# Ten fillers, one transfer of the tokens, an earlier third projection and more copies on DVE at the start of an eight-core transformer kernel

## The chip, the cores and the metric

The kernel runs on the 8 cores of one Trainium2 chip. Every core computes half of the 512 tokens of one of four sequences and shares nothing with the others while it runs. The metric is the device time of the slowest core in microseconds (us). Five engines of a core work in order, each through its own list of instructions: PE multiplies matrices, DVE and ACT work on what PE leaves in PSUM, POOL works in SBUF, and SP issues transfers. They wait for each other on semaphores.

## What is computed

Two layers, each an attention and a feed-forward part, each followed by a layer norm. The change touches only the first attention, which is cut down here from the reference:

```python
q = (x @ Wq).reshape(B, T, 2 * H, D).transpose(0, 2, 1, 3) * scaling
kv = x @ Wkv
k, v = jnp.split(kv, 2, axis=-1)
dots = jnp.einsum('bhqd,bhkd->bhqk', q, k)
attn_w = jax.nn.softmax(dots, axis=-1)
attn_w = attn_w.reshape(B, H, 2, T, T)
attn_w = attn_w[:, :, 0] - lam * attn_w[:, :, 1]
attn = jnp.einsum('bhqk,bhkd->bhqd', attn_w, v)
attn = gamma * (attn / (rms + EPS)) * (1.0 - LAMBDA_INIT)
x = _layernorm(x + attn @ Wout)
```

There are 8 heads, and each head's weights are the difference of two softmaxes over 512 keys. All arithmetic is float32; where float16 is used, a value is split into a high and a low half.

## The kernel before, in words

**Groups and tiles.** The 8 heads form four groups of two. For each group PE projects the tokens into queries and keys (`project`, `("qk", g)`, line 381, two float32 matmuls of 512 columns). ACT writes the high halves (`high_qk`, line 547) and DVE the low halves (`low_qk`, line 643); transfers then copy the halves into `q_stack` and `k_stack` (lines 288 and 273), six per group. The values are projected in two pieces (`("v", 0)` and `("v", 1)`, line 385) and copied out by ACT (line 552). A group has 8 tiles, so there are 32: tile n is one head and 128 queries, with both of its softmaxes.

**One tile.** PE computes two blocks of scores (line 394). DVE takes their row maxima (line 649) and ACT the exponentials (lines 562 and 563). For every pair of tiles DVE works out the factor that weighs the second softmax (`ratio`, lines 656 and 661). The two are then joined: by POOL for three tiles in four (lines 324 and 326, the first 28 tiles), by DVE for the others (line 668). PE turns the joined tile (line 406) into PSUM bank 6, ACT or DVE copies it out (`take`, lines 265 and 263), and PE multiplies it with the values (line 418).

**What sets the order.** Each engine's list is written out by step n. In step n PE issues the scores of tile n+2, turns tile n-4, and may add a projection (`A.extra`) or fillers (matmuls on a constant, line 425); DVE's step holds the copy of tile n-4 where that is its own, then the ratio (odd n), the maxima of tile n+2, a join, and the low halves of a projection. ACT's step holds exponentials, then a projection's high halves, then the copy of tile n-4. POOL runs through its joins, and after two of every three of them does one step of `Cutter`, which splits weights for later stages (lines 155, 158 and 161). The exponentials of tile n wait until tile n-6 is turned.

**Waits around the change.** The first group's projection waits for the tokens and its weights, the second for `w_in`, that is for all other weights of the stage. The first turned tile waits until the low halves of all four groups are done (`lo_done`), since the last projections use the same bank. Tiles 3, 11, 19, 27 and 30 are copied by DVE, all others by ACT.

Of the kernel before, what the change touches and what calls it, by code (L numbers as in the profile page):

```python
# [25 lines left out]
S = 512  # L26
# [54 lines left out]
class Plan0:  # L81
# [4 lines left out]
    def __init__(self):  # L86
        self.G, self.N = HP, 8 * HP

        self.pooled = [n for n in range(self.N - self.LAST) if n % 4]
        self.others = [n for n in range(self.N) if n not in self.pooled]  # L90

        self.dve_takes = [n for n in range(self.N - self.LAST) if n % 8 == 3] + [self.N - 2]

        self.square_steps = [8 * (g + 2) + self.TURN + 1 for g in range(self.EARLY)]
        self.first = [("qk", 0), ("qk", 1), ("v", 0)]
        self.extra = {-1: ("v", 1), 0: ("qk", 2), 2: ("qk", 3)}

        self.order = list(self.first)
        for n in range(-self.LEAD, self.N):
            if n + self.LEAD < self.N:  # L100
                self.order.append(("sc", n + self.LEAD))
        self.place = {use: i for i, use in enumerate(self.order)}
# [105 lines left out]
def layer0_attention(nc, M):  # L208
# [10 lines left out]
    w_first, w_in, x_in, small_in, out_in = sem("w_first"), sem("w_in"), sem("x_in"), sem("small_in"), sem("out_in")  # L219
# [15 lines left out]
    var, std, x1 = sem("var"), sem("std"), sem("x1")  # L235
# [45 lines left out]
    def sync(sp):  # L281
        def load(g):

            heads = slice(4 * g, 4 * g + 4)
            for dst, k, rows_ in ((M.Qs, 0, (0, 1)), (M.Ks, 1, (0, 2))):
                sp.wait_ge(hi_done, 2 * g + k + 1)
                for r in rows_:
                    sp.dma_start(dst[r:SROWS:3, heads, :], M.qk[g][:, 0, k, :]).then_inc(stack_in[g], 16)
            if g:
                for k in range(2):  # L290
                    load_low(sp, g, k)

        for half in range(2):
            cols = slice(half * S // 2, (half + 1) * S // 2)
            sp.dma_start(M.xT[:, cols], M.I["xT"][:, cols]).then_inc(x_in, 16)
        sp.dma_start(M.Wqk[:, 1:4], M.I["Wqk"][:, 1:4]).then_inc(w_in, 16)
        for dst, src in ((M.Wv[:], M.I["Wv"]), (M.ident[:], M.I["ident"])):
            sp.dma_start(dst, src).then_inc(w_in, 16)
        sp.dma_start(M.lam[:], M.I["lam"].rearrange("(o k) d -> o k d", o=1).broadcast_to([P, 4, DH0])).then_inc(small_in, 16)
        sp.dma_start(M.eps[:], M.I["eps"]).then_inc(small_in, 16)  # L300
        load(0)
        load_chunks(sp, M, 0, 2)
        load(1)
        load_chunks(sp, M, 2, NSTAGE)
        for dst, src in ((M.Wout[:], M.I["Wout"].rearrange("(h p) n -> p h n", p=P)), (M.gam0[:], M.I["gamma0"]),
                         (M.x[:], M.I["x"].rearrange("(t p) d -> p t d", p=P)), (M.headmean[:], M.I["headmean"])):
            sp.dma_start(dst, src).then_inc(out_in, 16)
        load(2)
        load_chunks(sp, M, NSTAGE, NSTAGE + 2)
        load(3)  # L310
        load_chunks(sp, M, NSTAGE + 2, NSTAGE + 6)

        sp.wait_ge(scored, N)
        M.load_next(sp)
        load_chunks(sp, M, NSTAGE + 6, M.cuts[0] // 3 + NSTAGE)
# [40 lines left out]
    def tensor(pe):  # L356
        def slot(use):
            if use in A.place:
                last = A.last_user(use)
            else:  # L360
                last = {("v", 1): None, ("qk", 2): ("v", 1), ("qk", 3): ("qk", 2)}[use]
            if last is not None:
                if last[0] == "sc":
                    pe.wait_ge(exp_done, last[1] + 1)
                elif last[0] == "qk":
                    pe.wait_ge(lo_done, 2 * (last[1] + 1))
                else:
                    pe.wait_ge(v_out, last[1] + 1)
            return A.bank(use)

        def project(use):
            bank = slot(use)
            if use[0] == "qk":
                g = use[1]
                if g == 0:
                    pe.wait_ge(x_in, 16 * 2)
                    pe.wait_ge(w_first, 16)
                elif g == 1:
                    pe.wait_ge(w_in, 16 * 3)
                for k in range(2):  # L380
                    pe.matmul(PS[:, bank + k, :], M.Wqk[:, g, k, :], M.xT[:], start=True, stop=True).then_inc(qk_ready, 1)  # L381
            else:
                for i in range(2):
                    t = (2 * use[1] + i) * P
                    mm = pe.matmul(PS[:, bank + i, :], M.xT[:, t:t + P], M.Wv[:], start=True, stop=True)
                mm.then_inc(v_ready, 1)
# [1127 lines left out]
def build(nc, I, out):  # L1514
    M = Memory()
    M.I, M.out = I, out
    with ExitStack() as ctx:
        def sb(name, shape, dt=F32):
# [7 lines left out]

        M.cuts = (3 * 10, 3 * 12, 3 * 15)

        M.fill = dict(start=6, tile=2, norm=16, x1=4, process=4, agg=4, norm2=11, xnT=4, compare=2, acts3=2, parts=2, ffn_end=20,
                      l1_start=6, l1_max=3, l1_divide=5, l1_norm=13)  # L1530
        M.masked, M.counted = (ctx.enter_context(nc.semaphore(n)) for n in ("masked", "counted"))
        M.rows_out, M.picked, M.turns = (ctx.enter_context(nc.semaphore(n)) for n in ("rows_out", "picked", "turns"))
# [219 lines left out]
```

## Time and profile before

| | before |
|---|---|
| median of 3 runs | 258.56 us (257.83 to 260.67) |
| profiled execution, its own time | 256.84 us |
| its span on the slowest core (core 4) | 255.2 us |
| spans of the 8 cores | 251.9 to 255.2 us |
| PE / DVE / ACT / POOL busy, core 4 | 82% / 63% / 53% / 50% |

The profile is that of one execution; its time holds 1.6 us more than the span of its slowest core. "Busy" is the share of the span in which an engine worked; an engine's idle time matters only where another waits for what it does next. All stamps are microseconds from the start of a core's span.

### The profile page before, as it was taken

What the parts mean: (1) busy time and instruction counts of PE and PEld (TensorE: products, weight loads), DVE (VectorE), ACT (ScalarE), POOL (GpSimd) and SP (SyncE); (2) the same over time, 40 slices, a digit from 0 to 9 for tenths busy, and PEclk for the clock granted to TensorE, in tenths of its full rate; (3) what the DMA queues carried; (4) which work ended last, traced back from release to release, by engine and by line L of the source; (5) the groups of instructions that cost most, each with busy time, mean ns of one, the idle gap of its engine ahead of it and who ended that gap; (6) DMA issues with size and microseconds to landing.
All of it is one profiled execution on the core that took longest, in us unless ns stands there. A gap on an engine that the chain in (4) does not pass through costs nothing.

```text
span 255.2 us, 4921 instructions; the slowest of 8 cores (251.9 to 255.2 us)
## 1 busy us (share of the span) xinstructions
PE 209.5 (82%) x1443; PEld 110.4 (43%) x1443; DVE 161.5 (63%) x324; ACT 135.9 (53%) x305; POOL 127.7 (50%) x159
## 2 busy tenths in 40 slices
PE   4966698898897798898986779698999888858971
PEld 1422244333343456745532335353233334647971
DVE  0278658898858772733906368444987603399994
ACT  2268389989959932067005030221066774596870
POOL 1037749999989728204046640002076793164660
PEclk9998789999889999999999956999999999999998
DMA  5599801010101599900002220002010000000000
GB/s 129 153 220 254 229 25 44 1 41 1 44 0 41 96 317 237 205 13 1 4 0 57 67 85 0 0 3 93 0 33 12 3 1 3 0 0 3 4 3 21
DMA packets 18170, 15.57 MB, mean 61 GB/s; under 512 B 2880, under 2 KB 15040, under 8 KB 18144
## 3 DMA queue, kind: packets, MB, share of 16 engines
q1 hardware_dynamic: 17664, 14.73, 23.4%
q10 hardware_dynamic: 432, 0.39, 0.5%
q8 instruction: 12, 0.20, 0.3%
q14 instruction: 14, 0.11, 0.2%
q0 software_dynamic: 48, 0.13, 0.1%
HBM read 11.38 MB, written 0.13 MB: 45 GB/s over the span
## 4 chain that ended last, share of the span: by engine, by line
PE 46%; DVE 16%; issue 15%; POOL 9%; ACT 7%; DMA 4%; POOLq 1%; DVEq 1%; SPq 1%; ACTq 0%
PE PS L425 5%; PE PS L823 4%; PE PS L381 4%; PE PS L1152 3%; PE PS L1133 3%; POOL exp_ring L324 3%; DVE turned L1237 3%; PE PS L406 3%; POOL exp_ring L326 2%; PE PS L418 2%; PE PS L394 2%; PE PS L1106 2%; DMA x_transposed<-in_xT 2%; PE PS L198 1%; ACT exp_ring L562 1%
## 5 line engine op out<-in xcount | busy, mean ns | idle before, releaser
L649 DVE TENSOR_REDUCE neg_max<-PS 128x2 f32<-128x1024 f32 x32 | 37.9, 1213 | 3.2 <-PE PS L394 3.0
L326 POOL TENSOR_TENSOR exp_ring<-exp_ring 128x512 f32<-128x512 f32 x21 | 28.3, 1346 | 3.1
L425 PE MATMUL PS<-warm 128*128 128x512 f16 x94 | 26.6, 399 | 1.9 <-DVE warm L672 1.9
L1211 ACT ACTIVATE exp_ring<-PS 128x512 f32<-128x512 f32 x32 | 17.2, 605 | 17.7 <-PE PS L1133 17.5
L406 PE MATMUL PS<-ident,exp_ring 128*128 128x128 f32 x128 | 21.2, 291 | 5.4 <-POOL exp_ring L326 3.0
L1404 POOL TENSOR_TENSOR turned<-exp_ring 128x512 f32<-128x512 f32 x14 | 16.4, 1176 | 16.9 <-ACT exp_ring L1368 14.6
L394 PE MATMUL PS<-k_stack,q_stack 96*128 96x512 f16 x64 | 19.5, 394 | 5.5 <-ACT exp_ring L563 4.3
L562 ACT ACTIVATE exp_ring<-PS,neg_max 128x512 f32<-128x512 f32 x32 | 22.5, 703 | 2.4 <-DVE neg_max L649 2.2
L823 PE MATMUL PS<-warm 128*128 128x512 f16 x79 | 23.6, 424 | 0.0
L406 PEld LDWEIGHTS PS<-ident,exp_ring 128*128 128x128 f32 x128 | 15.3, 149 | 17.9 <-issue 16.6
L1237 DVE TENSOR_REDUCE turned<-PS 128x2 f32<-128x1024 f32 x16 | 18.8, 1221 | 6.7 <-PE PS L1113 6.7
L563 ACT ACTIVATE exp_ring<-PS,neg_max 128x512 f32<-128x512 f32 x32 | 22.6, 706 | 0.0
L265 ACT ACTIVATE turned<-PS 128x512 f32<-128x512 f32 x27 | 16.5, 613 | 11.0 <-PE PS L406 11.0
L161 POOL TENSOR_TENSOR expert_halves<-w_stage,expert_halves 128x512 f16<-128x512 f32 x18 | 21.4, 1190 | 1.9
L324 POOL TENSOR_SCALAR exp_ring<-exp_ring,cc 128x512 f32<-128x512 f32 x21 | 15.0, 713 | 7.0 <-DVE cc L661 7.0
L1339 PE MATMUL PS<-expert_halves,exp_ring 128*128 128x128 f16 x72 | 12.9, 219 | 4.8 <-DVE exp_ring L1471 4.8
L1471 DVE TENSOR_TENSOR exp_ring<-turned,exp_ring 128x512 f16<-128x512 f32 x18 | 15.7, 896 | 0.2 <-DVE turned L1423 0.2
L381 PE MATMUL PS<-x_transposed,Wqk 128*128 128x512 f32 x16 | 11.3, 859 | 5.1 <-DVE o_squared L643 2.2
L198 PEld LDWEIGHTS PS<-ones,turned 128*128 128x128 f16 x144 | 8.7, 101 | 14.7 <-issue 9.4
L394 PEld LDWEIGHTS PS<-k_stack,q_stack 96*128 96x128 f16 x64 | 4.8, 100 | 23.1 <-issue 22.2
L418 PE MATMUL PS<-turned,V 128*64 128x512 f32 x48 | 13.8, 652 | 1.0 <-DVE rms L697 1.0
L1081 POOL TENSOR_SCALAR turned<-qk_parts,q_stack 128x256 f16<-128x256 f16 x16 | 7.4, 479 | 13.8 <-DVE qk_parts L1243 13.8
(232 smaller groups left out, 466.3 us busy)
## 6 DMA issues: line engine op xcount, KB each, us to landing
w_stage<-in_fcT SPq DMA_DIRECT2D x8, 256.0 KB, 3.3
k_stack<-in_piwT SPq DMA_DIRECT2D x1, 2048.0 KB, 10.5
w_stage<-in_prT SPq DMA_DIRECT2D x8, 256.0 KB, 3.6
k_stack<-qk_parts SPq DMA_DIRECT2D x7, 128.0 KB, 2.7
q_stack<-o_squared SPq DMA_DIRECT2D x6, 128.0 KB, 3.2
k_stack<-o_squared SPq DMA_DIRECT2D x6, 128.0 KB, 3.2
q_stack<-qk_parts SPq DMA_DIRECT2D x5, 128.0 KB, 4.6
w_stage<-in_patT SPq DMA_DIRECT2D x2, 256.0 KB, 4.8
```

The source lines that it names most:

```text
L161: nc.gpsimd.tensor_tensor(lo, w, hi, ALU.subtract).then_inc(M.cut, 1)
L324: nc.gpsimd.tensor_scalar(c, c, M.cc[:, n % 8:n % 8 + 1], 1.0, ALU.mult, ALU.mult).then_inc(weighed, 1)
L326: nc.gpsimd.tensor_tensor(a, a, c, ALU.add).then_inc(joined[1], 1)
L381: pe.matmul(PS[:, bank + k, :], M.Wqk[:, g, k, :], M.xT[:], start=True, stop=True).then_inc(qk_ready, 1)
L394: mm = pe.matmul(PS[:, bank + half, :], stack(M.Qs, g, 2 * j + half)[:, qt * P:(qt + 1) * P], stack(M.Ks, g, 2 * j + half), start=True, st ...
L406: mm = pe.transpose(PS[:, 6, kt * P:(kt + 1) * P], M.Pr[:, 2 * n % PRING, kt * P:(kt + 1) * P], M.ident[:])
L425: pe.matmul(PS[:, 7, :], M.warm[:, 0:P], M.warm[:], start=True, stop=True)
L562: nc.scalar.activation(out[0], PS[:, bank, :], ACT.Exp, bias=neg[0], accum_out=M.s1[:, qt, 2 * g + j:2 * g + j + 1])
L563: nc.scalar.activation(out[1], PS[:, bank + 1, :], ACT.Exp, bias=neg[1], accum_out=M.s2[:, n % 8:n % 8 + 1]).then_inc(exp_done, 1)
L649: nc.vector.tensor_reduce(M.nm0[:, n % 4, :], PS[:, bank:bank + 2, :], AX.X, ALU.max, negate=True).then_inc(maxed, 1)
L823: pe.matmul(PS[:, bank, :], M.warm[:, 0:P], M.warm[:], start=True, stop=True)
L1237: nc.vector.tensor_reduce(cols, PS[:, bank:bank + 2, :], AX.X, ALU.max, negate=True).then_inc(freed, 1)
```

## The change

Four edits in the first attention. Ten fillers run ahead of the first projection instead of six. The transposed tokens come in one transfer of 256 KB, where two of 128 KB each carried half of the columns. The third group's projection moves from step 0 to a place ahead of the first piece of the values, and the fourth group's from step 2 to step 1; the waits for the shared banks 6 and 7 follow the new order. Tiles 7, 15 and 23 are copied by DVE instead of ACT.

```diff
-        self.dve_takes = [n for n in range(self.N - self.LAST) if n % 8 == 3] + [self.N - 2]
+        self.dve_takes = [n for n in range(self.N - self.LAST) if n % 4 == 3] + [self.N - 2]
...
-        self.first = [("qk", 0), ("qk", 1), ("v", 0)]
-        self.extra = {-1: ("v", 1), 0: ("qk", 2), 2: ("qk", 3)}
-
-        self.order = list(self.first)
+        self.first = [("qk", 0), ("qk", 1), ("qk", 2), ("v", 0)]
+        self.extra = {-1: ("v", 1), 1: ("qk", 3)}
+
+        self.order = [use for use in self.first if use != ("qk", 2)]
...
-        for half in range(2):
-            cols = slice(half * S // 2, (half + 1) * S // 2)
-            sp.dma_start(M.xT[:, cols], M.I["xT"][:, cols]).then_inc(x_in, 16)
+        sp.dma_start(M.xT[:], M.I["xT"]).then_inc(x_in, 16)
...
-                last = {("v", 1): None, ("qk", 2): ("v", 1), ("qk", 3): ("qk", 2)}[use]
+                last = {("qk", 2): None, ("v", 1): ("qk", 2), ("qk", 3): ("v", 1)}[use]
...
-                    pe.wait_ge(x_in, 16 * 2)
+                    pe.wait_ge(x_in, 16)
...
-        M.fill = dict(start=6, tile=2, norm=16, x1=4, process=4, agg=4, norm2=11, xnT=4, compare=2, acts3=2, parts=2, ffn_end=20,
+        M.fill = dict(start=10, tile=2, norm=16, x1=4, process=4, agg=4, norm2=11, xnT=4, compare=2, acts3=2, parts=2, ffn_end=20,
```

How this stands on the engines (the line numbers of the changed kernel are lower by two). On PE, from the program's start to the first turned tile, `x_transposed` with `Wqk` is a group's projection, with `Wv` the values, `k_stack` with `q_stack` a tile's scores, and `ident` with `exp_ring` a turned tile. Before:

```order
L425 MATMUL PS<-warm 128x512 x6
L381 MATMUL PS<-x_transposed,Wqk 128x512 x4
L385 MATMUL PS<-Wv,x_transposed 128x512 x2
L394 MATMUL PS<-k_stack,q_stack 128x512 x4
L385 MATMUL PS<-Wv,x_transposed 128x512 x2
L394 MATMUL PS<-k_stack,q_stack 128x512 x2
L381 MATMUL PS<-x_transposed,Wqk 128x512 x2
L394 MATMUL PS<-k_stack,q_stack 128x512 x4
L381 MATMUL PS<-x_transposed,Wqk 128x512 x2
L394 MATMUL PS<-k_stack,q_stack 128x512 x4
L406 MATMUL PS<-ident,exp_ring 128x128 x4
```

On PE, the same stretch in the changed kernel:

```order
L423 MATMUL PS<-warm 128x512 x10
L379 MATMUL PS<-x_transposed,Wqk 128x512 x6
L383 MATMUL PS<-Wv,x_transposed 128x512 x2
L392 MATMUL PS<-k_stack,q_stack 128x512 x4
L383 MATMUL PS<-Wv,x_transposed 128x512 x2
L392 MATMUL PS<-k_stack,q_stack 128x512 x4
L379 MATMUL PS<-x_transposed,Wqk 128x512 x2
L392 MATMUL PS<-k_stack,q_stack 128x512 x6
L404 MATMUL PS<-ident,exp_ring 128x128 x4
```

Three projections now stand ahead of the first scores, and one instead of two stands between the scores of the first tiles and the first turned tile.

On DVE, steps 1 to 3, from the first ratio (its last row is the one with `cc`) to the second; `o_squared` is where the halves of groups 2 and 3 lie, `neg_max0` the maxima. Before:

```order
L661 SCALAR_TENSOR_TENSOR cc<-s1,nlam,s2 128x2
L649 TENSOR_REDUCE neg_max0<-PS 128x2
L643 SCALAR_TENSOR_TENSOR o_squared<-PS,o_squared 128x512 x2
L649 TENSOR_REDUCE neg_max0<-PS 128x2
L668 SCALAR_TENSOR_TENSOR exp_ring<-exp_ring,cc 128x512
L656 RECIPROCAL s2<-s2 128x2
```

On DVE, the same steps in the changed kernel:

```order
L659 SCALAR_TENSOR_TENSOR cc<-s1,nlam,s2 128x2
L647 TENSOR_REDUCE neg_max0<-PS 128x2 x2
L666 SCALAR_TENSOR_TENSOR exp_ring<-exp_ring,cc 128x512
L641 SCALAR_TENSOR_TENSOR o_squared<-PS,o_squared 128x512 x2
L654 RECIPROCAL s2<-s2 128x2
```

The third group's low halves have left this stretch (they now follow those of groups 0 and 1, ahead of all maxima), and the fourth group's have come into it, behind the join of tile 0.

On DVE, steps 10 and 11, from the join of tile 8 to the maxima of step 11. Before:

```order
L668 SCALAR_TENSOR_TENSOR exp_ring<-exp_ring,cc 128x512
L656 RECIPROCAL s2<-s2 128x2
L661 SCALAR_TENSOR_TENSOR cc<-s1,nlam,s2 128x2
L649 TENSOR_REDUCE neg_max0<-PS 128x2 x2
L656 RECIPROCAL s2<-s2 128x2
```

On DVE, the same steps in the changed kernel:

```order
L666 SCALAR_TENSOR_TENSOR exp_ring<-exp_ring,cc 128x512
L263 COPY turned<-PS 128x4x128
L654 RECIPROCAL s2<-s2 128x2
L659 SCALAR_TENSOR_TENSOR cc<-s1,nlam,s2 128x2
L647 TENSOR_REDUCE neg_max0<-PS 128x2 x2
```

The copy of tile 7 (`turned`) now stands ahead of the ratio of tiles 10 and 11; those of tiles 15 and 23 stand ahead of the ratios of steps 19 and 27.

## Rows read from the trace of the kernel before

**Rows 1.** Spans and granted clock of cores 2 and 4.

```profile
core 2: 253.9 us, clock 0.957
...
core 4: 255.2 us, clock 0.955
```

**Rows 2.** Core 4 by stretches: length, busy us of PE, PEld, DVE, ACT, POOL; PEclk, DMA, GB/s.

```profile
60.00:65.00 5.00, 3.93 (x23) 2.00 (x22) 4.45 (x6) 5.00 (x15) 4.85 (x6) 1.00 0.04 4
```

**Rows 3.** Core 4, timeline of the start: start, length, engine, line, operation, [idle before <-releaser].

```profile
1.87 2.72 PE L425 MATMUL PS<-warm 128*128 128x512 f16 x6 [1.87 <-DVE warm L672]
...
6.09 5.85 PE L381 MATMUL PS<-x_transposed,Wqk 128*128 128x512 f32 x8 [1.50 <-DMA x_transposed<-in_xT]
...
10.61 1.20 SPq L288 DMA_DIRECT2D k_stack<-qk_parts  x2
...
14.79 1.02 PE L394 MATMUL PS<-k_stack,q_stack 96*128 96x512 f16 x4 [1.14 <-DMA k_stack<-qk_parts]
```

**Rows 4.** Core 3, timeline of the start.

```profile
4.46 2.69 PE L381 MATMUL PS<-x_transposed,Wqk 128*128 128x512 f32 x4
...
9.56 3.55 PE L381 MATMUL PS<-x_transposed,Wqk 128*128 128x512 f32 x4 [2.41 <-DMA ident<-in_ident]
```

**Rows 5.** Core 2, timeline of the start.

```profile
7.75 0.60 ACT L547 ACTIVATE qk_parts<-PS 128x512 f16<-128x512 f32 x1 [0.26 <-PE PS L381]
...
8.99 1.19 SPq L288 DMA_DIRECT2D k_stack<-qk_parts  x2
9.05 1.95 PE L381 MATMUL PS<-x_transposed,Wqk 128*128 128x512 f32 x4 [1.41 <-DMA ident<-in_ident]
...
10.85 1.88 PE L385 MATMUL PS<-Wv,x_transposed 128*128 128x512 f32 x4
...
14.64 1.02 PE L394 MATMUL PS<-k_stack,q_stack 96*128 96x512 f16 x4 [1.91 <-DMA k_stack<-qk_parts]
```

**Rows 6.** Core 4, timeline between the first scores and the third ratio.

```profile
19.32 1.96 PE L381 MATMUL PS<-x_transposed,Wqk 128*128 128x512 f32 x4 [1.35 <-ACT V L552]
...
24.38 3.52 PE L381 MATMUL PS<-x_transposed,Wqk 128*128 128x512 f32 x4 [2.24 <-DVE o_squared L643]
...
31.00 1.09 PE L406 MATMUL PS<-ident,exp_ring 128*128 128x128 f32 x4 [2.24 <-DVE o_squared L643]
...
34.64 0.17 DVE L656 RECIPROCAL s<-s 128x2 f32<-128x2 f32 x1 [2.65 <-ACT exp_ring L563]
```

**Rows 7.** Core 4, POOL's timeline: joins of tiles 2, 3, 5 and 6, one Cutter step.

```profile
26.61 0.69 POOL L324 TENSOR_SCALAR exp_ring<-exp_ring,cc 128x512 f32<-128x512 f32 x1 [1.95 <-DVE cc L661]
...
30.12 1.27 POOL L326 TENSOR_TENSOR exp_ring<-exp_ring 128x512 f32<-128x512 f32 x1
35.32 0.69 POOL L324 TENSOR_SCALAR exp_ring<-exp_ring,cc 128x512 f32<-128x512 f32 x1 [3.93 <-DVE cc L661]
...
37.39 1.69 POOL L161 TENSOR_TENSOR expert_halves<-w_stage,expert_halves 128x512 f16<-128x512 f32 x1
39.28 0.69 POOL L324 TENSOR_SCALAR exp_ring<-exp_ring,cc 128x512 f32<-128x512 f32 x1 [0.19 <-DVE cc L661]
```

**Rows 8.** Core 2, POOL's timeline: joins of tiles 2 and 6.

```profile
26.46 0.69 POOL L324 TENSOR_SCALAR exp_ring<-exp_ring,cc 128x512 f32<-128x512 f32 x1 [2.63 <-DVE cc L661]
...
37.09 0.69 POOL L324 TENSOR_SCALAR exp_ring<-exp_ring,cc 128x512 f32<-128x512 f32 x1 [0.19 <-DVE cc L661]
```

**Rows 9.** Cores 4 and 2, PE's timeline: the first turn of the normed tokens.

```profile
110.35 0.71 PE L511 MATMUL PS<-ident,x_tokens 128*128 128x128 f32 x4
...
107.29 0.71 PE L511 MATMUL PS<-ident,x_tokens 128*128 128x128 f32 x4
```

**Rows 10.** Core 4, timeline around DVE's copy of tile 19.

```profile
72.17 0.62 POOL L158 TENSOR_SCALAR w_stage<-w_stage 128x512 f32<-128x512 f32 x1
72.24 0.69 DVE L263 COPY turned<-PS 128x512 f32<-128x512 f32 x1 [2.02 <-PE PS L406]
...
73.56 0.70 POOL L324 TENSOR_SCALAR exp_ring<-exp_ring,cc 128x512 f32<-128x512 f32 x1 [0.77 <-DVE cc L661]
```

## The prediction

> **What bounds the kernel now.** I read the spans of all cores first, then the chain of waits, then the timeline of the start on several cores, then POOL's timeline. The time is that of the slowest core, core 4, but core 2 needs longer behind the first attention [rows 1, 9]: from the first turn of the normed tokens to the end it is 253.9 - 107.29 = 146.6 us there and 255.2 - 110.35 = 144.85 us on core 4. A gain in the first attention is therefore capped by core 2, and I follow both.
>
> In the body of the attention POOL sets the pace: 4.85 of 5 us busy, with ACT at 5.00 and DVE at 4.45 close behind [rows 2]. POOL's joins then follow each other without waits, so what POOL has lost by the join of tile 6 stays lost: from there to the turn of the normed tokens it is 110.35 - 39.28 = 71.07 us on core 4 and 107.29 - 37.09 = 70.20 on core 2 [rows 7 to 9]. So I split the span into four pieces: the first scores, from there to the join of tile 6, 70.20 to the normed tokens, and 146.6 to the end.
>
> Before the join of tile 6, POOL waits. On core 4 it stands 3.93 us ahead of the join of tile 5, for a ratio [rows 7]. That ratio waits 2.65 us for exponentials; they wait behind ACT's copy of the first turned tile; and PE turns that tile at 31.00, after 2.24 us of waiting for DVE's low halves of the fourth projection [rows 6]. The fourth projection itself began only at 24.38, 2.24 us late for the low halves of the third, and ran at half speed (3.52 us, against 1.96 for the third). The reader is to see one chain: two projections in series between the first scores and the first turned tile.
>
> **The start (fillers, transfer, third projection ahead).** Six fillers take 2.72 us [rows 3], 0.45 each, so ten end at 1.87 + 4.5 = 6.4. Core 4 now starts its first projection at 6.09, when the tokens land, after 1.50 us of idling, and the first eight passes take 5.85 us; four take 1.95 at the 2.4 GHz level (core 2 [rows 5]) and 3.55 at the 1.2 GHz level (core 3 [rows 4]), so more than half of the eight ran at the lower one. On core 3 the tokens came while PE was still busy with fillers: its first four passes took 2.69 us from 4.46 [rows 4], so the level rose to 2.4 GHz within them, where PE had worked without a gap since 1.87. I read from this that ten fillers bring PE to the full level by 6.4. The first projection then takes 1.95 us and ends at 8.35. Half a microsecond less issue for the tokens (one issue in place of two) hides behind the fillers: I cost it at nothing, and if the tokens came after 6.4 it would be paid one for one.
>
> The second projection waits for the other weights, which on cores 2 and 3 let it start at 9.05 and 9.56 [rows 4, 5]. This wait is now the next in line. Idle there is 0.7 to 1.2 us; 1.41 us of it left core 2 at the full level, 2.41 us cost core 3 the level. Then PE does two projections and the first values: 1.80 + 1.80 + 1.88 = 5.5 us (the distances in rows 5), so it is free for scores at 14.5 on core 2, 15.0 on core 3.
>
> The stacks of the first group set the other limit. SP issues the keys' copies 1.24 us after ACT's second eviction begins [rows 5], here at 8.4 + 1.24 = 9.65. From that issue to the first scores it took 4.18 us on core 4 [rows 3] and 5.65 on core 2 [rows 5], where the six copies are bunched as they will be now. That gives 13.8 to 15.3. I take **14.5**, where both limits meet, against 14.79 on core 4 and 14.64 on core 2 now: the moved projection fills PE's wait for the stacks (1.14 and 1.91 us, rows 3 and 5), and the start as a whole gains next to nothing.
>
> **From the first scores to the join of tile 6.** To the join of tile 2 it is 11.82 us on both cores now [rows 3, 5, 7, 8]. DVE, which ends that stretch, has one pair of low halves in it before and after, so I keep 11.8 (11.1 if the maxima of tile 3, no longer behind the third projection on PE, come 0.7 sooner). Behind it the first turned tile waits only for the fourth projection's low halves, which now stand ahead of the second ratio. On core 4 the third ratio came 34.64 - 31.00 = 3.64 us after the first turn; POOL's own work from the join of tile 2 through that of tile 3 is 31.39 - 26.61 = 4.8 us [rows 7]. So the ratio is there first, and the 3.93 us go: tile 5 follows at 4.8. Tile 6 follows after join and Cutter step, 39.08 - 35.32 = 3.75 us (3.3 if the Cutter step is not stretched). The sum is 11.8 + 4.8 + 3.75 = **20.35**, against 24.49 on core 4 and 22.45 on core 2. What is late next is POOL itself.
>
> **DVE's three more copies.** Each takes 0.69 us of DVE [rows 10] and saves ACT about as much; ACT is not the bound, so its relief counts nothing. Each stands ahead of a ratio for which POOL waits later. The existing copies show the price: 0.19 us of waiting at tile 6 [rows 7], 0.77 at tile 22 on core 4 [rows 10], where PE was slow. I take 0.1 each, **0.3** together, bounds 0 and 3 x 0.77 = 2.3. Beside the copy at 72.24 POOL's Cutter step kept 0.62 us [rows 10], so the copy does not hold POOL up. The Trainium skill (SBUF — State Buffer, Who interferes with whom) says that copies can enter a mode that takes the port pair DVE shares with GpSimd, and that the later of two instructions then waits for the whole of the earlier. By it up to 3 x 0.69 = 2.1 us would come on top; in this case's rows the copy, whose source is PSUM, does not do it.
>
> **The sum.** Core 2: 14.5 + 20.35 + 70.20 + 0.3 + 146.6 = 251.95. Core 4: 14.5 + 20.35 + 70.20 + 0.3 + 144.85 = 250.2. Slowest 251.95 against 255.2: 3.25 us less, or 253.6 against the profiled execution's 256.84. The median of the runs shown is 258.56; less the same 3.25 it is **255.3 us**.
>
> **Rivals.**
> - *The stacks land early too* (first scores at 13.8, tile 2 after 11.1, step 3.3): 1.85 us less, 253.4. For it: core 4's 4.18 us; against it: the bunched copies of core 2.
> - *DVE becomes the bound* with its copies, 2.3 instead of 0.3: 257.3. For it: DVE at 4.45 of 5; against: the wait at tile 6 is 0.19. The port rule would land in the same place.
> - *The fillers do not do what they are for*: the level is still low at 6.4. Four passes take 3.55 [rows 4], the first projection ends at 9.95, SP's keys go at 11.2, the first scores come at 15.5: 1.0 us more, 256.3.
> - *The weights come late*, and the projections now ahead of the scores pay for it: slower. If PE idles 2.4 us behind the first projection, that is, if the weights land after 10.75, it falls to the low level as core 3 did: 10.8 + 3.55 + 1.80 + 1.88 = 18.0 for the first scores, and with core 2's present 22.45 behind them, nothing given back, 18.0 + 22.45 + 70.20 + 146.6 = 257.25, or 260.6. For it: the same weights stand on the same queue, and three transfers share it. Against: 9.05 to 9.56 today.
>
> **Chances.** Forecast 0.6, stacks early 0.1, DVE bound 0.12, fillers without effect 0.08, weights late 0.1. About 1%, 2.6 us, is what a measurement of this kernel can tell from no change; the forecast lies only 0.7 us beyond it, so I give 0.5 of its 0.6 to faster. Faster: 0.5 + 0.1 = 0.6; same: 0.1 + 0.12 + 0.08 = 0.3; slower 0.1. The range runs from the early stacks with all cores at core 4's shorter end (253.4 less part of 1.75, 252.4) to the copies' full price with stacks at 15.3 (255.3 + 2.0 + 0.8, near 257.9).
>
> **What would show it.** In the changed profile: fillers until 6.4 and the first projection in about 2 us; the second projection released by a weight's transfer at 9 to 9.6; first scores at 14.5; no wait over 0.5 us on POOL ahead of the join of tile 5; tile 6 some 20.4 us after the first scores; the same 70 us behind it. It is wrong if POOL waits for a ratio at tiles 10, 18 and 26 (DVE's copies), if PE's passes ahead of the scores take 0.86 us each, or if the stretch behind the normed tokens changes by more than the 2 us by which cores now differ.

## The result, and the profile after

| | before | changed |
|---|---|---|
| first measurement, four runs each | 259.0 us (257.8 to 260.7) | 264.7 us (264.1 to 267.1) |
| ratio, 95% interval | | 1.023, 1.015 to 1.032 |
| span of the slowest core, profiled run | 255.2 us | 262.2 us |
| changed kernel again: chips 4, 4, 15 and 2 | 258.8 to 261.1 us | 253.9, 254.9, 254.1, 254.5 us |
| changed kernel again: chip 14 | 259.1 us | 264.2 us |

The forecast of 255.3 us missed the first measurement by 9.4 us and on the wrong side. The kernel before, too, has runs in which two or more cores have a mean granted clock under 0.88 (17 of the 64 that stand beside the later runs, at 266.8 to 275.0 us); the medians count such runs, the ratios leave them out.

The first view of the changed kernel is that of all its cores, with their spans and mean granted clock, against 0.957 and 0.955 before [rows 1].

```profile
core 0: 260.8 us, clock 0.851
core 3: 262.2 us, clock 0.848
core 7: 262.0 us, clock 0.846
die 0 (median of its cores): 261.3 us, clock 0.848
die 1 (median of its cores): 260.7 us, clock 0.853
```

All eight cores lost a tenth of their clock. The page's row of the granted clock, in forty slices of 6.55 us, shows where, and the row of the chain that ended last shows what it did to the bound (PE had 46% of the chain before and POOL 9%).

```profile
PEclk9987588888888885788888855789999999999998
...
PE 60%; DVE 15%; issue 10%; ACT 7%; DMA 3%; POOL 1%; POOLq 1%; DVEq 1%; SPq 0%; ACTq 0%
```

From the third slice to the 27th the row reads 8, broken by lower falls. Stretches of core 3 give the value (columns: stretch, length, busy of PE, PEld, DVE, ACT, POOL, then the granted clock, DMA share, GB/s).

```profile
8.00:11.00 3.00, 3.00 (x9) 1.33 (x8) 1.38 (x2) 1.19 (x2) 0.00 (x0) 1.00 0.36 75
...
15.00:16.00 1.00, 1.00 (x5) 0.56 (x3) 0.63 (x1) 0.38 (x2) 0.84 (x2) 0.81 0.93 289
100.00:106.00 6.00, 6.00 (x30) 6.00 (x29) 1.48 (x4) 0.18 (x1) 1.16 (x1) 0.50 0.78 217
108.00:118.00 10.00, 9.94 (x44) 4.72 (x44) 4.23 (x18) 4.44 (x10) 0.74 (x2) 0.81 0.01 2
```

The row reads 1.00 to 12 or 14 us, then on every core 0.81 to about 174 us, broken by shorter stretches at 0.50, 100 to 106 us among them. Its first microseconds need care: core 3's fillers take 0.44 us each, where fillers at the full level take 0.21, so PE came to the full level only behind them (at 7.4 us, where the trace's clock record begins). No core of the profiled run before showed 0.81 anywhere. The timelines of core 3, PE's and then POOL's with the joins of tiles 2, 5, 6 and 27, and the line of the first turn of the normed tokens show that what was planned took place up to the join of tile 6 (start, length, engine, line, operation, idle before and its releaser).

```profile
1.87 4.43 PE L423 MATMUL PS<-warm 128*128 128x512 f16 x10 [1.87 <-DVE warm L670]
6.44 5.86 PE L379 MATMUL PS<-x_transposed,Wqk 128*128 128x512 f32 x12
12.13 2.03 PE L383 MATMUL PS<-Wv,x_transposed 128*128 128x512 f32 x4
14.58 1.21 PE L392 MATMUL PS<-k_stack,q_stack 96*128 96x512 f16 x4 [0.41 <-DMA k_stack<-qk_parts]
```

```profile
26.18 0.69 POOL L322 TENSOR_SCALAR exp_ring<-exp_ring,cc 128x512 f32<-128x512 f32 x1 [2.32 <-DVE cc L659]
...
31.13 0.69 POOL L322 TENSOR_SCALAR exp_ring<-exp_ring,cc 128x512 f32<-128x512 f32 x1 [0.19 <-DVE cc L659]
...
35.09 0.69 POOL L322 TENSOR_SCALAR exp_ring<-exp_ring,cc 128x512 f32<-128x512 f32 x1 [0.19 <-DVE cc L659]
...
81.19 0.69 POOL L322 TENSOR_SCALAR exp_ring<-exp_ring,cc 128x512 f32<-128x512 f32 x1
```

```profile
L509 PE MATMUL PS<-ident,x_tokens x4: 306/306/306, 112.8 to 113.2; 128*128 128x128 f32 x4
```

The 3.93 us that POOL stood ahead of the join of tile 5 [rows 7] are 0.19, and tile 6 is joined at 35.09 instead of 39.28 on core 4. But the normed tokens are turned at 112.8 instead of 107.3 to 110.4 [rows 9]: the 4 us are lost again, and 2 to 5 more, between the join of tile 6 and that turn. Nearly all of this lies behind POOL's last join, that of tile 27, where POOL has nothing left to join and PE is the bound: 112.8 - 81.2 = 31.6 us, where core 2 took 107.29 - 82.42 = 24.9 before the change.

```profile
82.42 0.69 POOL L324 TENSOR_SCALAR exp_ring<-exp_ring,cc 128x512 f32<-128x512 f32 x1
```

### The profile page after: what moved, and what is told of

Same layout as the page of the kernel before. It is cut to its first block, busy times and chain, and to the rows that moved or that the text cites. A ratio compares the mean times of both kernels' runs of the same rounds, so it can differ in the third digit from the quotient of the medians.

```text
span 262.0 us, 4929 instructions; the slowest of 8 cores (260.3 to 262.2 us)
## 1 busy us (share of the span) xinstructions
PE 229.0 (87%) x1447; PEld 120.4 (46%) x1447; DVE 162.8 (62%) x327; ACT 134.5 (51%) x302; POOL 127.9 (49%) x159
## 4 chain that ended last, share of the span: by engine, by line
PE 60%; DVE 15%; issue 10%; ACT 7%; DMA 3%; POOL 1%; POOLq 1%; DVEq 1%; SPq 0%; ACTq 0%
PE PS L423 7%; PE PS L416 6%; PE PS L821 5%; PE PS L404 5%; PE PS L392 4%; PE PS L1150 3%; PE PS L1131 3%; DVE neg_max L647 3%; DVE turned L1235 3%; PE PS L453 2%; PE PS L379 2%; ACT exp_ring L560 2%; DMA Wqk<-in_Wqk 2%; PE PS L1104 2%; ACT exp_ring L561 2%
## 5 line engine op out<-in xcount | busy, mean ns | idle before, releaser
L423 PE MATMUL PS<-warm 128*128 128x512 f16 x98 | 32.9, 461 | 1.9 <-DVE warm L670 1.9
L324 POOL TENSOR_TENSOR exp_ring<-exp_ring 128x512 f32<-128x512 f32 x21 | 27.7, 1318 | 3.1
L821 PE MATMUL PS<-warm 128*128 128x512 f16 x79 | 26.4, 464 | 0.0
L392 PE MATMUL PS<-k_stack,q_stack 96*128 96x512 f16 x64 | 22.8, 452 | 4.1 <-ACT exp_ring L561 3.6
L404 PE MATMUL PS<-ident,exp_ring 128*128 128x128 f32 x128 | 23.6, 316 | 1.6 <-ACT turned L265 0.9
L404 PEld LDWEIGHTS PS<-ident,exp_ring 128*128 128x128 f32 x128 | 17.1, 159 | 16.0 <-issue 15.2
L161 POOL TENSOR_TENSOR expert_halves<-w_stage,expert_halves 128x512 f16<-128x512 f32 x18 | 22.0, 1220 | 1.9
L265 ACT ACTIVATE turned<-PS 128x512 f32<-128x512 f32 x24 | 14.4, 600 | 12.7 <-PE PS L404 12.7
L322 POOL TENSOR_SCALAR exp_ring<-exp_ring,cc 128x512 f32<-128x512 f32 x21 | 14.5, 690 | 4.1 <-DVE cc L659 4.1
L416 PE MATMUL PS<-turned,V 128*64 128x512 f32 x48 | 15.4, 722 | 1.3 <-DVE rms L695 1.3
L198 PEld LDWEIGHTS PS<-ones,turned 128*128 128x128 f16 x144 | 9.4, 106 | 14.7 <-issue 14.4
L158 POOL TENSOR_SCALAR w_stage<-w_stage 128x512 f32<-128x512 f32 x20 | 12.6, 628 | 2.4 <-POOL expert_halves L155 2.0
```

The lines of the kernel that those rows point to most:

```text
L161: nc.gpsimd.tensor_tensor(lo, w, hi, ALU.subtract).then_inc(M.cut, 1)
L324: nc.gpsimd.tensor_tensor(a, a, c, ALU.add).then_inc(joined[1], 1)
L392: mm = pe.matmul(PS[:, bank + half, :], stack(M.Qs, g, 2 * j + half)[:, qt * P:(qt + 1) * P], stack(M.Ks, g, 2 * j + half), start=True, st ...
L404: mm = pe.transpose(PS[:, 6, kt * P:(kt + 1) * P], M.Pr[:, 2 * n % PRING, kt * P:(kt + 1) * P], M.ident[:])
L416: mm = pe.matmul(PS[DV0 * j:DV0 * (j + 1), 7, :], M.V[:, kt, P * g + DV0 * j:P * g + DV0 * (j + 1)], M.turned[:, g % 2, j, kt, :], start=( ...
L423: pe.matmul(PS[:, 7, :], M.warm[:, 0:P], M.warm[:], start=True, stop=True)
```

## The experiments

Two theories stood at the start. **Burst**: closing PE's gaps at the start (ten fillers, the moved projection) makes a stretch of work on all eight cores to which 0.81 is granted. Its forms differ in what counts: the four fillers, the moved projection, both, the length, or the numbers that the fillers multiply. **Chip**: the same kernel is granted 0.81 on one chip (or in its state at the hour) and not on another. Every run states its chip; that of the first measurement is not on record.

### Which part brings 0.81: four variants on chip 2

`a_six`, the changed kernel with six fillers:

```diff
-M.fill = dict(start=10,
+M.fill = dict(start=6,
```

> The changed kernel with six fillers at the start again; one transfer of the tokens, the moved projection and the added copies stay. Theory F (the four added fillers make PE's stretch before the first scores full at 2.4 GHz, and the granted clock of 0.81 from about 12 us on all eight cores follows from that): no core shows 0.81, the first tile of normed tokens is turned within 106 to 111 us as before the change, and the time is 254 to 259 us. Theory M (the moved projection alone is enough, since it fills PE's wait for the stacks): 0.81 stands on all cores from about 13 to 16 us, and the time is 262 to 266 us. Theory N (0.81 has nothing to do with the start): 0.81 again and 262 to 266 us here and in the three runs beside it.

`b_ten`, the kernel before with ten:

```diff
-M.fill = dict(start=6,
+M.fill = dict(start=10,
```

> The kernel before with ten fillers at the start in place of six, nothing else. Theory F: the first projections run at the full level, 1.95 us instead of 3.55, and 0.81 comes on all cores at 12 to 15 us; 261 to 265 us. Theory M: no 0.81, since PE still waits for the stacks; the first projections cheaper, 257 to 259 us. A third theory, B (it takes both: ten fillers and the moved projection, an unbroken stretch of matmuls from 1.9 to 14 us): no 0.81 here and none with six fillers and the moved projection either; 256 to 259 us in both.

`b_early`, the kernel before with the moved projection alone:

```diff
-self.first = [("qk", 0), ("qk", 1), ("v", 0)]
+self.first = [("qk", 0), ("qk", 1), ("qk", 2), ("v", 0)]
```

> The kernel before with the third group's projection ahead of the first values, as in the change; six fillers, two transfers of the tokens and the copies as before. Theory M: 0.81 on all cores from 13 to 16 us and 262 to 266 us. Theories F and B: no 0.81, the join of tile 6 about 2 us earlier than before the change, 255 to 259 us.

`a_zero`, the changed kernel with fillers of zeros:

```diff
-nc.vector.memset(M.warm[:], 1.0)
+nc.vector.memset(M.warm[:], 0.0)
```

> The changed kernel with the constant that the fillers multiply set to 0 in place of 1, everywhere in the kernel; the fillers' number, size and place stay. If what the matmuls multiply counts for the lower level (theory F in the form that the added fillers draw the current): the first projections still run at 1.95 us, but no 0.81 follows, and the time is 252 to 257 us. If only that PE is busy counts, 0.81 stands from 12 to 14 us on all cores as in the changed kernel and the time is 262 to 266 us. If fillers of zeros do not raise the level at all, the first projections take 3.5 us again and the time is that of the kernel without them, 258 us or more.

| run | us | ratio to before, 95% interval |
|---|---|---|
| a_six | 254.9 | 0.984, 0.975 to 0.992 |
| b_ten | 261.7 | 0.998, 0.991 to 1.005 |
| b_early | 255.3 | 0.986, 0.980 to 0.993 |
| a_zero | 255.2 | 0.986, 0.979 to 0.993 |

No profiled run of the four shows 0.81. The median of `b_ten` counts four of its ten runs, at 265.8 to 272.3 us, in which two cores have a mean clock of 0.85 to 0.86; so do four of the 13 of the kernel before beside it, and none of the twelve of the other three. Two readings: the moved projection alone makes the gain, and ten fillers alone make none. PE then stands 2.49 us ahead of the first scores for the stacks and 2.24 us ahead of the fourth projection and of the first turned tile, as before the change; here core 0 of `b_ten`:

```profile
14.19 1.02 PE L394 MATMUL PS<-k_stack,q_stack 96*128 96x512 f16 x4 [2.49 <-DMA k_stack<-qk_parts]
...
23.78 3.56 PE L381 MATMUL PS<-x_transposed,Wqk 128*128 128x512 f32 x4 [2.24 <-DVE o_squared L643]
...
30.45 1.08 PE L406 MATMUL PS<-ident,exp_ring 128*128 128x128 f32 x4 [2.24 <-DVE o_squared L643]
```

Also, `a_six` is `b_early` with the one transfer and DVE's copies added, and they differ by 0.4 us: those two edits have no price that shows. On 0.81 the set proved less than it seemed, since the changed kernel itself had not yet run on this chip.

### The changed kernel on a second chip (chip 4)

`again` has no edit. `b_ten_early` is the kernel before with both edits of `b_ten` and `b_early`; `a_eight` has `start=8`; `a_half` lets the first attention's fillers multiply half of the rows:

```diff
-pe.matmul(PS[:, 7, :], M.warm[:, 0:P], M.warm[:], start=True, stop=True)
+pe.matmul(PS[:, 7, :], M.warm[0:64, 0:P], M.warm[0:64, :], start=True, stop=True)
```

> The changed kernel itself, word for word, on the same chip and beside the next three. If the lower level belongs to the kernel: 0.81 on all eight cores from 12 to 14 us, 262 to 267 us. If it belonged to the chip or the hour of the first measurement: no 0.81 and 253 to 257 us, as with six fillers or with fillers of zeros.

> The kernel before with ten fillers and the moved projection together; two transfers of the tokens and DVE's copies as before the change. Theory D (ten fillers of ones and no gap of PE behind the projections are enough, and the other two edits have no part in it): 0.81 on all cores from 12 to 16 us and 261 to 266 us. Theory E (the transfer in one piece, which starts all projections at once, or DVE's added copies have a part in it): no 0.81 on most cores and 253 to 257 us.

> The changed kernel with eight fillers, half of the way from six (254.9 us, no 0.81) to ten (264.7 us, 0.81 on all cores). If the fall comes once the stretch of full level before the first scores is long enough, eight stand near the edge: some cores with 0.81 and a time between, 255 to 264 us, not the same from run to run. If only the unbroken ten do it: no 0.81 and 253 to 256 us, the best of the series.

> The changed kernel with ten fillers that multiply 64 of the 128 rows (in the first attention alone); number, length and place stay. With zeros in all rows there was no 0.81. If what the fillers switch counts, half of it lies between: 0.81 on fewer cores or later, or none, 253 to 262 us. If zeros were special in another way and any fillers of ones do it: 0.81 on all cores at 12 to 14 us and 262 to 267 us.

| run | us | ratio to before, 95% interval |
|---|---|---|
| again | 253.9 | 0.975, 0.965 to 0.985 |
| b_ten_early | 254.2 | 0.980, 0.973 to 0.986 |
| a_eight | 255.5 | 0.981, 0.973 to 0.990 |
| a_half | 275.5 | 1.060, 1.051 to 1.069 |

`again` overturned the notion that 0.81 belongs to the changed kernel: the same program, word for word, is 2.5% faster than before here, with no 0.81. What the variants of the first set lacked need not be what kept them at the full level. `b_ten_early` within 0.3 us of `again` says once more that the transfer and the copies have no price that shows. One of the five runs of `a_eight` was like the first measurement on half of the chip: 265.06 us, with cores 0 to 3 at mean clocks of 0.85 to 0.87 and the other four at 0.96 to 0.99.

`a_half` shows no 0.81 either and is some 21 us slower by another fall. Core 1, columns as above:

```profile
8.00:24.00 16.00, 15.05 (x34) 5.80 (x32) 10.43 (x16) 9.66 (x20) 4.91 (x7) 1.00 0.79 191
26.00:56.00 30.00, 29.09 (x83) 11.88 (x84) 20.87 (x30) 19.95 (x54) 21.83 (x23) 0.51 0.32 77
```

With the half fillers between the tiles PE is busy nearly all of the 30 us and is granted 0.51; six cores of eight are like that (0.50 to 0.52), and cores 2 and 6 are granted 0.94. With fillers of zeros over all rows (`a_zero`) the same stretch is granted 0.92 to 1.00 on all eight cores. So fillers of zeros over all rows held the level, and fillers over 64 rows held it on two cores alone.

### Does the chip decide, or chance (chip 4 again)

Both kernels unchanged from above, in five rounds.

> The changed kernel itself once more, in five rounds, on whatever chip is free. It took 264.1 to 267.1 us with 0.81 on all eight cores in the four runs of the first measurement, and 252.4 to 256.7 without it in the four of the second, on another chip. If the chip decides: all runs of this chip alike, either 262 to 267 us with a mean granted clock of 0.84 to 0.86 on every core, or 252 to 257 us with 0.95 to 0.98. If it is chance from run to run: both kinds among the runs of one chip.

> The changed kernel with fillers that multiply zeros, on the same chip as the run beside it. Where the changed kernel shows 0.81 on this chip: if what the fillers multiply counts for it, none here and 252 to 257 us; if it does not, 262 to 267 us here too. Where the changed kernel shows no 0.81: 252 to 257 us for both, and the question stays as it was.

`again_2` took 254.9 us (252.6 to 256.4 in seven runs, 0.983, 0.977 to 0.989), `zero_2` 255.2 us (0.988, 0.982 to 0.993). None of the changed kernel's eleven runs on chip 4 was of the kind of the first measurement, and zeros gain nothing where ones do no harm. Three of the eleven runs of the kernel before beside them did have two or four cores at mean clocks of 0.81 to 0.86 (268.1 to 275.0 us), so on this chip both kinds occur.

### Length of the burst (chip 15)

`thirty` and `thirty_zero` are `again` and `a_zero` with

```diff
-M.fill = dict(start=10,
+M.fill = dict(start=30,
```

> The changed kernel once more, to stand beside the next three on one chip. Chip 4 gave it 252.4 to 256.7 us in eleven runs, the first measurement 264.1 to 267.1 in four. If a chip (or its state at the hour) decides whether this burst of work is granted 0.81, all runs here are of the one kind or all of the other, never half and half: 262 to 267 us, or 252 to 257 us.

> The changed kernel with six fillers at the start, beside it. Where the changed kernel shows 0.81 here: 253 to 257 us if the four added fillers make the difference, 262 to 266 us if the moved projection alone is enough. Where the changed kernel shows none: 253 to 257 us, no more than 1 us from it.

> The changed kernel with thirty fillers of ones at the start: twenty more at 0.21 us each, so the first projection starts 4.3 us later and the stretch without a gap is 4.3 us longer on every core. Theory L (a long enough unbroken stretch of full level, on all cores at once, brings 0.81 on any chip; the chips differ only in how much they bear): 0.81 on the cores from some 12 to 18 us, and 268 to 274 us. Theory C (the chip or its state decides, not the length): no 0.81 and only the 4.3 us of the fillers, 257 to 260 us.

> The same with zeros in the fillers: same number, length and place. Theory L in the form that the numbers multiplied count: no 0.81, 257 to 261 us. In the form that being busy counts: 0.81 as with thirty fillers of ones, 268 to 274 us. Theory C: 257 to 261 us, like the one with ones.

| run | us | ratio to before, 95% interval |
|---|---|---|
| again_3 | 254.1 | 0.980, 0.966 to 0.993 |
| six_2 | 255.6 | 0.984, 0.975 to 0.992 |
| thirty | 259.0 | 0.996, 0.993 to 1.000 |
| thirty_zero | 259.5 | 0.997, 0.993 to 1.000 |

Core 0 of `thirty` works without a gap from 1.9 to 18 us, and the row reads 1.00 all along:

```profile
2.00:10.00 8.00, 8.00 (x25) 2.94 (x24) 0.00 (x0) 1.30 (x2) 0.00 (x0) 1.00 0.83 148
10.00:18.00 8.00, 8.00 (x23) 3.48 (x21) 3.28 (x6) 3.26 (x6) 0.00 (x0) 1.00 0.44 114
```

Its fillers pass at the lower rate until about 8 us, so the burst at the full level is some 10 us long; in the first measurement it was 5 to 9 us from the rise to 0.81. `thirty` costs the 4.3 us of its twenty fillers, and a little more. Length by itself does not bring 0.81 on this chip; theory L fell. In four of the ten runs of `thirty_zero` (265.9 to 267.8 us) two cores have mean clocks of 0.85 to 0.87, as in six of the 19 of the kernel before beside it (two or four cores), so these falls do not tell the kernels apart. In `six_2` cores 6 and 7 alone came to 0.81, not at the start but at 168 us, and stayed there to about 252.

### The fall at the start, short (chip 2)

> The changed kernel on whatever chip is free, again beside a second kernel. Three chips have given it 252.4 to 256.7 us in fifteen runs without 0.81 from the start; the first measurement gave 264.1 to 267.1 with it. A fourth chip like those three: 252 to 257 us. The conditions of the first measurement: 262 to 267 us in every run, with a mean granted clock of 0.84 to 0.86 on all eight cores.

> The changed kernel with six fillers at the start, beside it. If the changed kernel shows 0.81 from 12 us here: 253 to 257 us if the four added fillers bring it, 262 to 267 us if the moved projection does. If it shows none: 253 to 257 us, within 1 us of the changed kernel.

The fifteen runs that the expectation of `again_4` counts were on two chips, 4 and 15, and this is again chip 2. `again_4` and `six_3` took 254.5 us (0.983, 0.975 to 0.991) and 254.8 us (0.985, 0.977 to 0.992). By their times both are the usual kind. But the profiled run of `again_4` shows what `again` had not: cores 0 to 3 are granted 0.81 from about 14 us on, as in the first measurement, and the level comes back. Core 0:

```profile
8.00:12.00 4.00, 4.00 (x11) 1.85 (x10) 2.36 (x5) 2.27 (x5) 0.00 (x0) 1.00 0.96 211
...
14.00:20.00 6.00, 5.77 (x15) 1.87 (x13) 4.85 (x8) 5.10 (x15) 4.93 (x7) 0.81 1.08 239
20.00:26.00 6.00, 3.55 (x17) 1.61 (x16) 5.83 (x9) 4.74 (x13) 3.38 (x5) 0.81 0.99 215
...
40.00:80.00 40.00, 33.52 (x179) 15.92 (x178) 35.22 (x52) 35.08 (x94) 37.93 (x41) 1.00 0.15 42
```

The 0.81 of `again_4` ends at 23 to 29 us; cores 1 to 3 are then at 0.50, and all four are at the full level by 31 us, not by 24 as the expectation of `again_5` has it. In `six_3` cores 0 to 5 show it, so it comes with six fillers as well: the four added ones are not needed for the fall. Nor does the core that falls need a burst of its own: core 3 of `six_3` stood 2.84 us ahead of its first projection, then took 8.76 us for the twelve passes that take 5.86 above, and at 13 us, still among them, it was granted 0.81. What the two kernels share is the moved projection; the profiled runs of the kernel before and of `b_ten`, without it, show none. The prices differ by how long the fall lasts: 10 to 15 us in `again_4`, 5 to 17 us in `six_3`, and then nothing in the time; in the first measurement 160 us, and 10 us.

### The fall at the start, long (chip 14)

> The changed kernel a last time. The run before it showed that on the second chip the first four cores can be granted 0.81 from some 13 us on and are at the full level again by 24 us, at 254.6 us. If the fall at the start is common and only its length differs: 0.81 on some cores between 11 and 24 us, 252 to 257 us. If it holds on as in the first measurement: all eight cores at 0.81 to about 170 us, 262 to 267 us.

> The changed kernel with fillers of zeros beside it. If what the fillers multiply decides whether 0.81 comes at the start: none before 24 us on any core here, where the run beside it shows some; 252 to 257 us. If it comes here too on as many cores, the projections and values bring it and the fillers do not; the same time.

`again_5` took 264.2 us in five runs (263.0 to 265.7; no interval is given for it) and `zero_3` 264.6 us in four (264.4 to 269.3; 1.026, 1.015 to 1.038), beside 259.1 us before. The first measurement is back, and fillers of zeros do not avoid it: the form of the theory in which the numbers in the fillers count is out.

The profiled run of `again_5` is the best evidence of the study, since the two halves of the chip part in one and the same execution:

```profile
core 1: 261.4 us, clock 0.847
core 2: 260.7 us, clock 0.846
...
core 5: 248.7 us, clock 0.963
core 6: 249.5 us, clock 0.961
```

Stretches of core 1, then of core 5: up to 12 us they work alike, then one is granted 0.81 and the other 1.00.

```profile
2.00:8.00 6.00, 6.00 (x14) 2.41 (x13) 0.00 (x0) 1.84 (x3) 0.00 (x0) 1.00 0.82 195
...
14.00:20.00 6.00, 5.77 (x15) 2.24 (x14) 4.45 (x7) 5.10 (x12) 4.68 (x6) 0.81 1.03 234
...
35.00:80.00 45.00, 41.60 (x193) 19.47 (x192) 39.09 (x54) 37.92 (x101) 42.11 (x45) 0.81 0.09 25
...
99.00:106.00 7.00, 7.00 (x35) 7.00 (x36) 1.49 (x4) 0.18 (x1) 1.32 (x2) 0.52 0.76 182
```

```profile
2.00:8.00 6.00, 5.64 (x15) 2.16 (x14) 0.64 (x1) 2.39 (x4) 0.00 (x0) 1.00 0.74 194
...
14.00:20.00 6.00, 5.15 (x15) 1.62 (x13) 4.59 (x8) 5.35 (x16) 4.68 (x7) 1.00 0.89 224
...
35.00:80.00 45.00, 38.39 (x202) 18.20 (x200) 39.46 (x58) 39.88 (x108) 42.45 (x45) 0.99 0.13 41
...
99.00:106.00 7.00, 6.80 (x36) 3.35 (x36) 4.12 (x19) 2.52 (x5) 0.00 (x0) 1.00 0.27 75
```

The groups of PE from 26 to 100 us, for core 1 and then core 5, give the price of one pass (busy, mean ns of one, idle before):

```profile
L404 PE MATMUL PS<-ident,exp_ring 128*128 128x128 f32 x125 | 23.0, 315 | 1.0 <-ACT turned L265 0.9
L392 PE MATMUL PS<-k_stack,q_stack 96*128 96x512 f16 x50 | 18.1, 450 | 2.3 <-ACT exp_ring L561 2.1
L416 PE MATMUL PS<-turned,V 128*64 128x512 f32 x48 | 15.4, 722 | 1.3 <-DVE rms L695 1.3
```

```profile
L404 PE MATMUL PS<-ident,exp_ring 128*128 128x128 f32 x120 | 19.5, 287 | 5.3 <-POOL exp_ring L324 3.6 <-DVE turned L263 1.4 <-issue 0.2
L392 PE MATMUL PS<-k_stack,q_stack 96*128 96x512 f16 x48 | 14.8, 390 | 3.6 <-ACT exp_ring L561 3.6
L416 PE MATMUL PS<-turned,V 128*64 128x512 f32 x48 | 12.9, 616 | 1.0 <-DVE rms L695 1.0
```

And the timelines of the two cores: join of tile 6, join of tile 27, an output projection, first turn of the normed tokens.

```profile
34.33 0.69 POOL L322 TENSOR_SCALAR exp_ring<-exp_ring,cc 128x512 f32<-128x512 f32 x1 [0.19 <-DVE cc L659]
...
80.42 0.70 POOL L322 TENSOR_SCALAR exp_ring<-exp_ring,cc 128x512 f32<-128x512 f32 x1
...
101.39 3.76 PE L453 MATMUL PS<-Wout,o 128*128 128x128 f32 x16
...
112.05 0.70 PE L509 MATMUL PS<-ident,x_tokens 128*128 128x128 f32 x4
```

```profile
32.63 0.69 POOL L322 TENSOR_SCALAR exp_ring<-exp_ring,cc 128x512 f32<-128x512 f32 x1 [0.19 <-DVE cc L659]
...
78.15 0.69 POOL L322 TENSOR_SCALAR exp_ring<-exp_ring,cc 128x512 f32<-128x512 f32 x1
...
94.65 2.03 PE L453 MATMUL PS<-Wout,o 128*128 128x128 f32 x16
...
103.04 0.71 PE L509 MATMUL PS<-ident,x_tokens 128*128 128x128 f32 x4
```

The body, from the join of tile 6 to that of tile 27, takes 46.1 us against 45.5: passes 10 to 17% longer fill idle time of PE, since POOL sets the pace there (42.1 of 45 us busy). On core 5 the turns (L404) stand idle 3.6 us for POOL's joins; on core 1 that wait is gone. Behind the join of tile 27 POOL's cover ends: 31.6 us against 24.9. Had the clock alone gone from 1.00 to 0.8125, 24.9 would be 30.6; the rest goes with the fall to 0.50 from 99 to 106 us, in which the output projection takes 3.76 us instead of 2.03. From the normed tokens to the end it is 149.3 us against 145.7. Together with the 1.7 us by which core 1 came later to tile 6 this is 1.7 + 0.6 + 6.7 + 3.7 = 12.7, the difference of the spans.

**What the runs settle, and what they don't.** The time of the first measurement comes from the granted clock, at 0.81 over the whole first attention; the paired cores of `again_5` show that. Where that long fall is absent the change gains 3.9 to 7.2 us at the median, 1.7 to 2.5% by the ratios, on three chips and nineteen runs. The numbers in the fillers don't decide, nor the length of the burst where it was tried, and the four added fillers are not needed for a short fall. That the change brings the fall is not shown. For it: on chip 14 all nine runs of the changed kernel and of its form with zeros had a mean clock under 0.87 on four cores or more, and of the seven of the kernel before beside them one had four such cores and one had two. Against it: on chips 2, 4 and 15 the kernel before had such cores, two or four of them, in 15 of 57 runs, and the changed kernel in none of 19. So the fall is a state that either kernel can meet, and the change may do no more than meet it on more cores on some chips.

The record also lets the two kernels be compared at a like clock, core by core. On cores with a mean clock of 0.84 to 0.86 the span is 259.6 to 264.1 us with the change (56 cores, median 261.4) and 263.0 to 268.5 before it (31 cores, 266.4). On cores at 0.94 or more the medians are 249.7 and 254.4 us. The change is thus worth 4.7 to 5.0 us at either clock, and the first measurement set a changed kernel with the fall beside a kernel before that, by its times of 257.8 to 260.7 us, met none. No trace of the kernel before with the fall was kept, so this rests on spans and means alone.

Open are what sets off the fall, what holds the level down for 160 us on one chip and lets it rise after 10 on another, and whether six fillers or the moved projection alone would have been spared on chip 14; that was not run there. So no version can be named that beats the kernel before on every chip.

## Why the prediction was wrong

Against core 3 of the first measurement, by the prediction's own pieces:

- **First scores**: 14.5 forecast, 14.58 measured. The fillers end at 6.30 instead of 6.4. The level rose a little later than forecast, at 7.4 us, so the twelve passes of the projections took 5.86 us; on core 2, where it rose at 6.0, they took 5.57. Another step in it missed: the weights' wait to 9.0 or 9.6 did not come; the twelve passes follow without a gap, and where the wait came (cores 0, 4 and 5) it was 0.40 to 0.67 us and over by 8.35. The stacks then set the time, with 0.41 us of waiting. On the other seven cores the first scores came at 13.1 to 14.5.
- **First scores to the join of tile 6**: 20.35 forecast, 20.51 measured; POOL's 3.93 us [rows 7] are 0.19.
- **DVE's copies and the transfer**: 0.3 us and nothing forecast; `a_six` and `b_early` differ by 0.4 us, `again` and `b_ten_early` by 0.3, so neither shows a price. The sign to look for did not come: on all eight cores POOL waits for no ratio at tiles 10 and 18, and 0.19 us at tile 26. Nor do the copies hold POOL up, which [rows 10], where POOL began first, could not show: its step at 67.95, begun inside the copy at 67.57, keeps its 0.62 us.
- **Join of tile 6 to the normed tokens**: 70.2 and 0.3 forecast, 77.7 measured. **This is the step that failed.** The piece was taken over from core 2 of the trace before [rows 8, 9] as if it were fixed, and with it a PE that idles under POOL at a granted clock of 1.00 [rows 2]. At 0.81 that held for the body, which POOL covers (46.1 us to the join of tile 27, against 45.3 on core 2 before), and failed for the 24.9 us behind that join, which POOL does not cover: they became 31.6.
- **Normed tokens to the end**: 146.6 forecast, 149.4 measured; the same cause, to 174 us. The prediction named a change of over 2 us here as a sign of being wrong, though without a cause.

The misses add up: 0.08 + 0.16 + 7.24 + 2.77 = 10.25 us, from 251.95 to 262.2.

Where the clock is full again by the join of tile 6, the two pieces hold: on core 2 of `again_4` the first scores come at 13.62, tile 6 at 33.98 (20.36 later), the normed tokens at 104.20 (70.22 later), the end at 249.7 (145.5 later). The 254 us of those runs are the forecast of 255.3, a little better. On the slowest core of that run part of the agreement is luck: core 4 ends at 252.3, near the 251.95 of the sum, but with 13.58 and 19.64 us in the first two pieces and 72.84 in the third, where its clock was at 0.50 for a while from 80 us on.

None of the rivals had a lower level behind the join of tile 6. Two had the 1.2 GHz level, both ahead of the first scores alone, and the one on the slower side (late weights) did not occur. A rival of the other kind was within reach of the argument, since the prediction itself had PE at the full level from 6.4 us and busy to 14.5 but for 0.7 to 1.2 us, and asked only what that would do for PE.

## What to carry to other kernels

A kernel that keeps TensorE busy on all cores deserves a rival in which the granted clock gives way: take the stretches that PE alone bounds, divide them by 0.81, and leave those that another engine covers as they are; here 24.9 us became 31.6 (30.6 by that division) while 45.5 became 46.1. A piece of the timeline may be carried over from the trace before only together with the clock that it was measured at. Two versions should be compared on cores with a like clock: here, by spans alone, that turns a loss of 2.3% into a gain of some 5 us at either clock. And a kernel whose clock falls on one chip and not on the next should be timed on several before a verdict, above all when one program can show both in the two halves of a chip.

## What the hardware showed

A third granted level, 0.81 (0.8125 in the traces' clock records), lies between 1.00 and 0.50. It came at 10.6 to 14.2 us from the start on all eight cores (first measurement, `zero_3`) and on cores 0 to 3 (`again_4`, `again_5`), at 11.7 to 17.7 us on cores 0 to 5 of `six_3`, and late on two cores alone (6 and 7 of `six_2` at 168 us, 0 and 1 of `six_3` at 226). In the runs with ten fillers PE had worked since 1.9 us with gaps of at most 0.7 us before the falls at the start; in `six_3` it had stood for 0.7 to 2.8 us. Over whole executions the falls go by pairs of cores: outside `a_half`, every run in which a core has a mean clock under 0.88 has its neighbour under 0.88 too (0 and 1, 2 and 3, 4 and 5, 6 and 7), 77 pairs without an exception. And the row of the granted clock reads 1.00 ahead of the first recorded change, also where the fillers pass at half rate (0.44 us each on core 3 of the first measurement).

The Trainium skill (TensorE: Matmul & The Clock Gate, Part 1, "Seeing it yourself") describes a peak-current limiter that takes a whole die to 13/16 of 2.4 GHz once three of its cores run dense matmuls, holds it while the load lasts, and is not tripped by operands of zeros or ones. The value agrees, as does the die of `again_5`, and it fits that fillers of zeros and of ones fared alike on chip 14. Where it differs the measurement decides: in `six_2` two cores fell and not four, and on core 0 of `again_4` the full level was back at 29 us, in a stretch in which the cores of `again_5` were at 0.81 or 0.50.
